# Adapter adds of gate and up as two 64-row matmuls, issued together at the end of the up block

**Trace summary.** The page is one execution under the profiler, slowest core; times in us unless marked ns, Lnnn a source line. Parts: engine busy times, 40 slices in busy tenths (PEclk is TensorE's granted clock), DMA queues, the critical chain, the costliest instruction groups (busy, mean ns, idle before and its releaser), DMA issues.

```text
span 247.1 us, 3461 instructions; the slowest of 8 cores (242.2 to 247.1 us)
## 1 busy us (share of the span) xinstructions
PE 231.2 (94%) x1348; PEld 203.5 (82%) x1348; DVE 161.7 (65%) x253; ACT 128.6 (52%) x213; POOL 16.2 (7%) x24
## 2 busy tenths in 40 slices
PE   6587999989999999999999999999999999999970
PEld 5376889878888888988888988889888888888970
DVE  2346896779866687657888657866856665564232
ACT  3436662568755566546777547755743333343010
POOL 7400360000000000000300000000000000000000
PEclk9999999999999999999999999999999999999996
DMA  5999599755865454444596445454653547300004
GB/s 112 210 280 298 199 289 289 307 174 171 261 247 172 170 172 170 170 170 172 164 301 215 172 171 172 170 170 170 194 199 137 204 159 267 121 3 0 0 3 170
DMA packets 8592, 44.43 MB, mean 180 GB/s; under 512 B 1056, under 2 KB 1968, under 8 KB 4224
## 3 DMA queue, kind: packets, MB, share of 16 engines
q1 hardware_dynamic: 7632, 40.37, 48.6%
q0 software_dynamic: 944, 3.84, 5.5%
HBM read 43.16 MB, written 1.05 MB: 179 GB/s over the span
## 4 chain that ended last, share of the span: by engine, by line
PE 78%; DMA 10%; DVE 6%; SPq 2%; ACT 2%; issue 1%; DVEq 0%; ACTq 0%
PE acc L746 73%; DMA raw<-in_weights 10%; PE proj L746 4%; DVE wlo L513 2%; SPq L259 1%; ACT whi L316 1%; DVE res L739 1%; SPq L255 1%; DVE res L611 1%; DVE res L615 0%; DVE bgu_f L522 0%; ACT rows_hi L316 0%; DVE x_both L513 0%; DVEq L109 0%; DVE r_gu L605 0%
## 5 line engine op out<-in xcount | busy, mean ns | idle before, releaser
L746 PE MATMUL acc<-x_both,whi 128*128 128x512 f32 (+1 forms) x424 | 148.1, 391 | 4.8 <-DVE x_both L513 4.8
L746 PE MATMUL acc<-x_both,wlo 128*128 128x256 f32 x408 | 115.6, 283 | 0.0
L513 DVE TENSOR_TENSOR wlo<-raw,whi 128x1024 fp32r<-128x1024 f32 (+2 forms) x76 | 88.7, 1167 | 34.1 <-ACT whi L316 34.1
L746 PEld LDWEIGHTS acc<-x_both,whi 128*128 128x128 f32 x424 | 79.9, 191 | 20.7 <-issue 5.0
L316 ACT ACTIVATE whi<-raw 128x1024 fp32r<-128x1024 f32 (+2 forms) x76 | 76.5, 1007 | 23.9 <-PE acc L746 13.7
L746 PEld LDWEIGHTS acc<-x_both,wlo 128*128 128x128 f32 x408 | 78.6, 193 | 1.3
L746 PE MATMUL acc<-act_both,whi 128*128 128x512 f32 (+1 forms) x189 | 59.9, 373 | 0.0
L746 PE MATMUL acc<-act_both,wlo 128*128 128x256 f32 x168 | 47.2, 281 | 0.0
L746 PEld LDWEIGHTS acc<-act_both,whi 128*128 128x128 f32 x189 | 34.2, 189 | 6.4
L746 PEld LDWEIGHTS acc<-act_both,wlo 128*128 128x128 f32 x168 | 31.8, 189 | 0.1
L316 ACT ACTIVATE x_both<-res 128x256 fp32r<-128x256 f32 (+2 forms) x20 | 9.2, 459 | 36.1 <-DVE res L628 17.1
(11 more groups left out here) (105 smaller groups left out, 128.4 us busy)
## 6 DMA issues: line engine op xcount, KB each, us to landing
raw<-in_weights SPq DMA_DIRECT2D x33, 1024.0 KB, 5.1
raw<-in_weights SPq DMA_DIRECT2D x4, 512.0 KB, 11.1
out_y<-res SPq DMA_DIRECT2D x3, 256.0 KB, 2.5
raw<-in_weights SPq DMA_DIRECT2D x4, 128.0 KB, 3.1
res<-in_x SPq DMA_DIRECT2D x2, 256.0 KB, 5.8
raw<-in_weights SPq DMA_DIRECT2D x2, 256.0 KB, 10.0
raw<-in_last_weights SPq DMA_DIRECT2D x1, 512.0 KB, 3.3
res<-in_x SPq DMA_DIRECT2D x1, 384.0 KB
```

Source lines behind the costliest of these rows:

```text
L513: return nc.vector.tensor_tensor(dst, src, hi.bitcast(F32), ALU.subtract)
L746: return pe.matmul(dst, stationary, moving, start=start, stop=stop)
```

**Starting point.**

- time, median of 3 runs: 247.81 us (247.3 to 249.35)
- span of the profiled execution, slowest core: 247.1 us (the eight cores: 242.2 to 247.1)
- PE busy: 231.2 us (94%)
- DVE busy: 161.7 us (65%)
- ACT busy: 128.6 us (52%)
- chain that ended last: PE 78%, DMA 10%, DVE 6%

**Reference program.**

```python
def lora_add(base, inp, A, B):
    Ab = A[layer_idx][lora_indices]
    Bb = B[layer_idx][lora_indices]
    t = jnp.einsum('bri,bni->bnr', Ab, inp)
    return base + jnp.einsum('bor,bnr->bno', Bb, t) * SCALE
gate = lora_add(jnp.einsum('bnh,fh->bnf', x, W_gate), x, A_gate, B_gate)
up = lora_add(jnp.einsum('bnh,fh->bnf', x, W_up), x, A_up, B_up)
act = jax.nn.silu(gate) * up
down = lora_add(jnp.einsum('bnf,hf->bnh', act, W_down), act, A_down, B_down)
```

**Change tried.** For the 21 full tiles both adds come behind the up group: gate's uses rows 0 to 63 of the factor and of `r_gu`, up's rows 64 to 127, into two banks. `r_gate` and `r_up` with their zeroing and their two VectorE instructions are gone. The tail tile's add is as before. Both groups of a full tile count as done only then.

```diff
--- before.py
+++ after.py
@@ -92,7 +92,7 @@
 FIRST_TAIL_AT = FULL + 8
 FOLD_AT = 9
 FOLD_A_AT = 15
-N_ZEROED = 8
+N_ZEROED = 6
 FIRST_ADD = 2
 WARM_UP = 14
 WIDE = range(KH - 1)
@@ -147,8 +147,6 @@
         fold_rows = sb("fold_rows", [P, RANK], F32R)
 
         r0 = sb("r0", [P, TB], F32R)
-        r_gate = sb("r_gate", [P, TB], F32R)
-        r_up = sb("r_up", [P, TB], F32R)
         r_gu = sb("r_gu", [P, TB], F32R)
         r_uv = sb("r_uv", [P, TB], F32R)
         rows_sum = sb("rows_sum", [P, TB], F32)
@@ -291,7 +289,7 @@
             pool.dma_start(ids_rule_sb[:], ids_rule).then_inc(ids_in, 16)
             pool.dma_start(bias_mask_sb[:], bias_mask).then_inc(bias_mask_in, 16)
 
-            for t in (a_first[:, :, GRP:P], b_first[:], r_gate[:], r_up[:], bgu_f[:, FULL * P:NF * P], fold_rows[:],
+            for t in (a_first[:, :, GRP:P], b_first[:], bgu_f[:, FULL * P:NF * P], fold_rows[:],
                       fold_low[:], ad_f[:, :, 0:GRP]):
                 nc.gpsimd.memset(t.bitcast(F32), 0.0).then_inc(zeroed, 1)
             pool.wait_ge(rows_known, 1)
@@ -700,8 +698,6 @@
             bgu_lo(0)
             sum_rows(tgu, T_GU)
             dve.wait_ge(t_rounded, T_GU)
-            rows_of(r_gate, rows_sum, slice(0, GRP))
-            rows_of(r_up, rows_sum, slice(GRP, P))
             rows_of(r_gu, rows_sum).then_inc(rows_ready, 1)
             for f in range(FULL):
                 if f == 0:
@@ -816,10 +812,14 @@
                 else:
                     thrice(bank(g), U_GU + g, k, x1hi[:, k, :], x1lo[:, k, :], k == 0)
 
-            def add_gu(f, up):
+            def add_gu(f):
                 pe.wait_ge(factor_done, F_BGU[bgu_part(f)])
-                rows = r_gu if f == FULL else r_up if up else r_gate
-                mm(bank(2 * f + up), bgu_f[:, tile(f)], rows[:], stop=True).then_inc(group_done, 1)
+                if f == FULL:
+                    mm(bank(2 * f), bgu_f[:, tile(f)], r_gu[:], stop=True).then_inc(group_done, 1)
+                    return
+                for up in range(2):
+                    rows = slice(up * GRP, (up + 1) * GRP)
+                    mm(bank(2 * f + up), bgu_f[rows, tile(f)], r_gu[rows], stop=True).then_inc(group_done, 1)
 
             def project_gu(k):
                 return project(tgu, agu_f[:, k, :], x1_both[:, k], k == 0, k == KH - 1)
@@ -851,9 +851,9 @@
                         gu_block(f, up, k)
                     if f == 1 and not up:
                         pe.wait_ge(rows_ready, T_GU)
-                        add_gu(0, 0)
-                        add_gu(0, 1)
-                    add_gu(f, up)
+                        add_gu(0)
+                    if up or f == FULL:
+                        add_gu(f)
                     if f >= HIDDEN_LAG and not up:
                         if f == HIDDEN_LAG:
                             pe.wait_ge(factor_done, F_AD)
```

**Effect.** The edit cost 2.7% of the run time.

The changed kernel takes 255.09 us (median of 4 runs, 254.75 to 255.44), the kernel before 248.17 us beside it: a ratio of 1.0269, interval 1.0236 to 1.0301. It is 6.9 us slower.

What follows compares the result with a forecast made beforehand. TensorE's gapless stream was taken to bound the kernel up to the down block: 247.8 - 2.4 (pairs) - 1.0 (earlier start) = 244.4 us; with a few tenths lost, 244.7 us, 8 times in 10 between 243.7 and 248.0.

Steps and rivals of the forecast that it cites:

- TensorE's stream sets the time there: From 51.7 to 174.4 us, up to the down block, TensorE is busy without a gap, so changes to its stream count in full.
- the two halves run side by side, each pair costing about one add: At the 21 pairs of adapter adds, both array halves run together, so each pair holds the stream about one add.
- 2.4 us less: Saving over the 21 pairs of adapter adds if the halves overlap: 21 x 0.115 us.
- the array drains before and after each pair, because the shape changes: Slower rival at the 21 pairs: 0.16 us latency shown twice each, 6.7 us more, 251.1 us; slower by over 1%: 0.07.
- the stream starts 0.98 us sooner without the two extra VectorE steps: Ahead of 51.69 us, r_gu follows the rounding directly without r_gate and r_up, so TensorE's wait shortens by 0.98 us.
- the later gate work would be free: Gate's group ends some 2.9 us later; bank and next weights should still be ready, with a little perhaps lost.

**Why the prediction was wrong.**

The prediction was 244.7 us, and the time is 255.09 us. The main cause is the change of shape on TensorE, from matmuls over 128 contraction rows to the pair over 64 and back, and it is measured. Each time the stream goes from 128-row matmuls to 64-row ones and back, the loads of weights no longer run ahead: from the low matmul ahead of the adds to the first low one behind them it is 0.86 us on average with the pair of 64 rows, and 0.58 us with two plain adds of 128 rows in the same place. With all 128 rows put back and the place of the adds kept, the stretch from the first add to the down block fell from 130.07 to 123.7 us, and the kernel took 249.45 us.

- **That TensorE's stream sets the time there: right.** The stretch grew by 7.2 to 7.3 us on every core, and the kernel by 6.9 us.
- **That the two halves run side by side, each pair costing about one add: half right.** They do: with both matmuls on the same half of the array each pair took 0.12 us longer to get through. But the step to "2.4 us less" failed. It counted the pair at the price of one plain add, and the way out of the 128-row shape and back at nothing. That way, the excursion, takes 0.86 us where the low matmul, one add and a wide matmul take 0.47 us (0.12 + 0.12 + 0.23), so 0.4 us is added to save 0.12 us. 21 x 0.27 us (0.86 less 0.58, unrounded) = 5.7 us is the net loss over two adds.
- **That the array drains before and after each pair, because the shape changes: named as the strongest way to slower, with 0.32 us per pair and 251.1 us, and given too little chance (0.07 for all that is slower by over 1%).** An extra time at each change of shape is what came. Its size was taken as the part of a matmul's length that doesn't hold the stream, twice; measured is 0.4 us. With each half alone in its old place, 40 excursions instead of 21, the kernel took 265.11 us (one run), and the stretch 16.8 us more than before, 0.42 us for each excursion and the steps behind it.
- The Trainium skill says of this, in "TensorEngine Tiling (Array Packing)", Key Properties, that "Mode switching requires drain: Changing tiling mode (not just tile) drains the TensorE". The traces agree with that rule as far as they go: the loads of the pair and of the wide matmul behind it start 0.21 and 0.31 us behind the matmul ahead of them, where the load of a plain add starts with it, and a second 64-row matmul on the same half, with no change of shape between, adds 0.12 us in all. That the array stands empty in between is not seen in them. The Trainium skill, in "TensorE: Matmul & The Clock Gate", Measured speedup vs the span model, adds about 4 ns for each further one of several matmuls packed side by side; here the second half of each pair starts 3 to 5 ns after the first.
- **That the stream starts 0.98 us sooner without the two extra VectorE steps: right in kind, too large as a term.** The distance into the first add is 0.21 us on all eight cores, the same as at every pair, where 0.72 to 1.14 us stood on three cores before, 0.39 us on one, and 0.12 us, a plain add's own, on the other four. So the wait was worth 0 to 1.0 us, by core; the sum took that of the profiled core for all. The difference between the 7.3 us of the stretch and the 6.9 us of the kernel has this size, but no run took this part alone, and the first add comes anywhere within 3.6 us from core to core in either kernel.
- **That the later gate work would be free: nearly.** ScalarE waits 39.4 us for gate groups instead of 13.4 us and still nothing waits for it. What wasn't foreseen is that the new place alone costs TensorE 0.9 us: with 128-row adds there the stretch is 123.7 us instead of 122.8 us (123.60 to 123.81 us by core), without any gap.

The balance of the stretch is 122.8 us, + 0.9 for the place, + 5.7 for 21 excursions over two plain adds each, = 129.4 of the 130.07 us measured. The rest, 0.7 us, fits the steps in the group behind each pair, 0.353 us from one wide matmul to the next where they are 0.347 us behind two plain adds; what sets those steps is open.

**What to carry to other kernels.**

On a TensorE stream without gaps, count a switch to another contraction size as an excursion with a price of its own, here 0.4 us there and back, and set it against what is saved inside; two half-height matmuls of 256 columns side by side saved 0.12 us and could not pay for it. Look, then, at what shape the matmuls on both sides have. As an estimate from these numbers, which no run tried: one pair loses 0.27 us against two plain adds, and each further pair in the same excursion would win back some 0.12 us, so from about the fourth pair in a row on halves could gain. Zero rows that let a small matmul keep its neighbours' shape are cheap: 0.12 us for a whole add here.

**What the runs showed of the hardware that was not expected.**

- The price of an excursion is the same for one half and for both halves side by side: a lone half cost 0.39 us over a plain add, and a pair had the same three distances (0.21 us into it, 0.31 us out of it, and 0.34 us instead of 0.23 us for the wide matmul behind it). Two matmuls on the same half cost 0.12 us more.
- The step from one wide matmul to the next has small levels without any idle time: about 0.347 us in the gate and up groups before, 0.353 us in the down block of both kernels. With plain 128-row adds moved to the end of the up block it is 0.353 us in the group behind the down projection's matmul, but 0.347 us behind the adds; with lone 64-row adds in the old places it is 0.353 us behind both. It changes with the order and the shape of the small matmuls, and 19 such groups of 7 steps, 0.006 us each, make 0.8 of the 0.9 us of the new place. Why, no run here shows.
